# Self attention in half-group steps, with split operands in every product and the division on GpSimd

**Trace summary.** How to read it: one execution, slowest core, us unless ns; L and a number is a source line. 1 busy time by engine, 2 the same in 40 slices (tenths; PEclk the granted TensorE clock), 3 DMA queues, 4 the chain that set the end, 5 groups by cost and what they waited for, 6 DMA issues and landing times. The chain is left out here.

```text
span 2459.2 us, 39117 instructions
## 1 busy us (share of the span) xinstructions
PE 2317.8 (94%) x13576; PEld 1954.8 (79%) x13576; DVE 1445.0 (59%) x2889; ACT 1084.7 (44%) x2557; POOL 900.5 (37%) x907
## 2 busy tenths in 40 slices
PE   7999999999999999988999999889989879999977
PEld 5888888888888888866888888768868868888856
DVE  5566666666666666665666666642246445666644
ACT  4444444444444444445454455320024435556531
POOL 6333333332333333214344333132146235545432
PEclk9999999999999999998999999989989889999978
DMA  4111101111111110012111110021023021000010
GB/s 138 42 41 41 41 23 24 41 41 41 41 40 35 40 41 15 10 33 89 44 44 43 43 43 17 1 86 50 1 90 100 2 67 30 14 17 14 1 31 35
DMA packets 83902, 97.41 MB, mean 40 GB/s; under 512 B 9056, under 2 KB 60384, under 8 KB 83808
## 3 DMA queue, kind: packets, MB, share of 16 engines
q1 hardware_dynamic: 83808, 96.15, 12.9%
HBM read 89.84 MB, written 6.29 MB: 39 GB/s over the span
## 5 line engine op out<-in xcount | busy, mean ns | idle before, releaser
L107 PE MATMUL quad<-self_w_lo,self_hT_hi 128*128 128x512 f32 (+1 forms) x1024 | 352.9, 345 | 0.0
L109 PE MATMUL quad<-self_w_hi,self_hT_hi 128*128 128x512 f32 (+1 forms) x1024 | 346.1, 338 | 0.0
L108 PE MATMUL quad<-self_w_hi,self_hT_lo 128*128 128x512 f32 (+1 forms) x1024 | 345.5, 337 | 0.0
L392 POOL TENSOR_TENSOR self_ms<-self_ss,self_epsilon 128x4 f32<-128x4 f32 x128 | 69.2, 541 | 546.2 <-DVE self_ss L465 542.0
L108 PEld LDWEIGHTS quad<-self_w_hi,self_hT_lo 128*128 128x128 f32 x1024 | 194.9, 190 | 24.2
L107 PEld LDWEIGHTS quad<-self_w_lo,self_hT_hi 128*128 128x128 f32 x1024 | 194.8, 190 | 23.8
L109 PEld LDWEIGHTS quad<-self_w_hi,self_hT_hi 128*128 128x128 f32 x1024 | 194.5, 190 | 21.4
L543 ACT ACTIVATE self_sq<-self_tok 128x512 f32<-128x512 f32 x128 | 80.7, 631 | 291.0 <-DVE self_tok L458 291.0
L554 ACT ACTIVATE self_probs<-quad,self_nmax 128x256 f32<-128x256 f32 x256 | 121.6, 475 | 187.3 <-DVE self_nmax L474 187.3
L1522 POOL TENSOR_SCALAR latent_probs<-latent_probs,latent_rsum 128x320 f32<-128x320 f32 x128 | 137.3, 1085 | 171.8 <-DVE latent_rsum L1580 171.8
L458 DVE TENSOR_TENSOR self_tok<-quad,self_bias 128x512 f32<-128x512 f32 x128 | 88.0, 687 | 112.2 <-PE quad L109 112.2
(11 more groups left out here) (335 smaller groups left out, 6428.7 us busy)
## 6 DMA issues: line engine op xcount, KB each, us to landing
self_raw<-in_L_attn_Wq_dram SPq DMA_DIRECT2D x16, 512.0 KB, 3.8
self_raw<-in_L_attn_Wk_dram SPq DMA_DIRECT2D x16, 512.0 KB, 4.9
self_raw<-in_L_attn_Wv_dram SPq DMA_DIRECT2D x16, 512.0 KB, 5.8
self_raw_o<-in_L_attn_Wo_dram SPq DMA_DIRECT2D x16, 512.0 KB, 6.5
context_raw_q<-in_L_xattn_q_dram SPq DMA_DIRECT2D x8, 1024.0 KB, 5.4
context_raw_o<-in_L_xattn_o_dram SPq DMA_DIRECT2D x8, 1024.0 KB, 5.2
experts_raw<-in_L_experts_dram SPq DMA_DIRECT2D x8, 1024.0 KB, 5.3
latent_raw<-in_L_xattn_q_dram SPq DMA_DIRECT2D x4, 768.0 KB, 4.8
```

Source lines behind the costliest of these rows:

```text
L107: pe.matmul(out, a_hi, b_lo, start=start, stop=False)
L108: pe.matmul(out, a_lo, b_hi, start=False, stop=False)
L109: return pe.matmul(out, a_hi, b_hi, start=False, stop=stop)
```

**Starting point.**

| | before |
|---|---|
| median of 3 runs | 2464.68 us (2459.8 to 2466.05) |
| profiled execution | 2461.08 us, span 2459.2 us |
| granted clock, mean | 0.967 |
| TensorE busy | 2317.8 us (94%) |
| VectorE busy | 1445.0 us (59%) |
| ScalarE busy | 1084.7 us (44%) |
| GpSimd busy | 900.5 us (37%) |
| self attention | from the start to about 1100 us |

**Reference program.**

```python
q = rmsnorm(x @ Wq + bq, gq)      # over the 128 columns of a head
k = rmsnorm(x @ Wk + bk, gk)
v = x @ Wv + bv
scores = einsum('bnhd,bmhd->bhnm', q, k) / sqrt(128)
attn = softmax(scores, axis=-1)
x = x + einsum('bhnm,bmhd->bnhd', attn, v).reshape(b, n, H * HD) @ Wo + bo
```

**Patch.**

- A step is half a group: two heads and two of the four sequences (4 tiles, 8 score tiles of 128 x 256). There are 32 steps, in a software pipeline with three steps live at once (`new`, `cur`, `old`), each engine with its own listed order.
- The projections give keys and values together (512 columns), and queries turned (weights stationary, 512 tokens moving), so that queries need no transposes. The squares of the turned queries are summed by one-column matmuls against ones, and the query's 1/rms goes into the scale of the exponent and of the row maximum.
- Scores and weighted sums use `product` (three fp32r matmuls on `hi` and `lo` halves); `qT`, `kT`, `v` and `probsT` become pairs. The biases of queries and values are added per partition.
- The key normalisation and the division of the probabilities move from VectorE to GpSimd.
- `bo` shares memory with `raw_o`, so the first Wo load comes after all bias additions of the norm. Weights are split in smaller pieces.

```diff
-    UNITS = B * HPG * QC
+    STEPS = GROUPS * HALVES
+    TOKENS = T // HALVES
+    UNITS = TOKENS // SEQ * HPG * QC
-                def divide(k, s):
-                    dve.wait_ge(score_free, k * UNITS + s + 1 + RING)
-                    dve.reciprocal(rsum[:, s % 4:s % 4 + 1], sums[:, s % 4:s % 4 + 1]).then_inc(rsum_ready, 1)
-                    dve.wait_ge(rsum_ready, k * UNITS + s + 1)
-                    dve.tensor_scalar(probs[:, s % 4, :], probs[:, s % 4, :], rsum[:, s % 4:s % 4 + 1], None,
-                                      ALU.mult).then_inc(probs_ready, 1)
+                def divide(st, u):
+                    if st.live:
+                        pool.wait_ge(rsum_ready, st.n * UNITS + (u + 1))
+                        row = probs[:, u % 4, :]
+                        pool.tensor_tensor(row, row, rsum[:, u % 4:u % 4 + 1].broadcast_to([P, SEQ]), ALU.mult)\
+                            .then_inc(probs_ready, 1)
+                sp.wait_ge(core.bias_added, norm.biased + TC)
                 load_wo(0)
...
+                def out_weights_hi(st, i):
+                    if st.live:
...
+                        if piece == 0:
+                            act.wait_ge(raw_o_loaded, st.n * (16 // HALVES) + 16)
+                        act.copy(wo.hi[:, st.par, h, cols], raw_o[:, h, cols]).then_inc(wo_hi_ready, 1)
...
+                def phase(new, cur, old):
+                    probs_hi(old, 5)
+                    out_weights_hi(new, 0)
+                    out_weights_hi(new, 1)
...
+                    values_hi(new, 0)
...
-                    pe.matmul(core.score[s % 2][:, 0:SEQ], qT[:, par, h, t0:t0 + P],
-                              kT[:, par, h, b * SEQ:(b + 1) * SEQ], start=True, stop=True).then_inc(score_ready, 1)
+                        product(pe, core.score[u % 2][:, 0:SEQ], qT.hi[:, st.ring, head(u), at],
+                                qT.lo[:, st.ring, head(u), at], kT.hi[:, st.ring, head(u), keys],
+                                kT.lo[:, st.ring, head(u), keys], start=True, stop=True).then_inc(score_ready, 1)
...
+                        for c in range(CHUNKS):
+                            last = pe.matmul(core.turn[bank][:, c:c + 1], sq_q[:, at_chunk(c)], ones[:],
+                                             start=True, stop=True)
...
+                def phase(new, cur, old):
+                    scores(cur, 0)
+                    output(old, 1)
+                    weigh(old, 2)
+                    turn_keys(cur, 2)
+                    keys_values(new, 0, 0)
+                    turn_probs(old, 6)
+                    keys_values(new, 0, 1)
+                    scores(cur, 1)
+                    turn_keys(cur, 3)
+                    scores(cur, 2)
+                    keys_values(new, 1, 0)
+                    turn_probs(old, 7)
+                    keys_values(new, 1, 1)
+                    turn_probs(cur, 0)
+                    queries(new, 0, 0)
+                    weigh(old, 3)
+                    queries(new, 0, 1)
+                    scores(cur, 3)
+                    turn_probs(cur, 1)
+                    turn_keys(new, 0)
+                    output(old, 2)
+                    scores(cur, 4)
+                    scores(cur, 5)
+                    output(old, 3)
+                    turn_probs(cur, 2)
+                    weigh(cur, 0)
...
+                    output(cur, 0)
```

More of the change, by code:

```diff
@@ new lines, in self_attention, with __init__ @@
+    TURN_USES = [("k", 2, 1), ("p", 6, 2), ("k", 3, 1), ("p", 7, 2), ("p", 0, 1), ("p", 1, 1), ("k", 0, 0),
+                 ("p", 2, 1), ("k", 1, 0), ("q", 0, 0), ("p", 3, 1), ("q", 1, 0), ("p", 4, 1), ("p", 5, 1)]
+    class Step:
+        def __init__(self, n, four, lag):
+            self.phase, self.lag, self.n = n, lag, n - lag
+            self.live = not isinstance(n, int) or 0 <= n - lag < STEPS
+            self.ring = (four - lag) % 2
+            self.half = (four - lag) % HALVES
+            self.par = (four - lag) // HALVES % 2
+            self.group = (n - lag) // HALVES if isinstance(n, int) else None
@@ new lines, in uses_in, with use @@
+    def uses_in(uses, n):
+        return [(what, i) for what, i, lag in uses if 0 <= n - lag < STEPS]
+    def use(uses, what, i, step):
+        lag = next(l for w, j, l in uses if (w, j) == (what, i))
+        n = step.phase + (lag - step.lag)
+        if isinstance(n, int):
+            before = sum(len(uses_in(uses, p)) for p in range(n)) + uses_in(uses, n).index((what, i))
+            return before, before % 2
+        first = len(uses_in(uses, 0)) + len(uses_in(uses, 1)) - 2 * len(uses)
+        place = [u[:2] for u in uses].index((what, i))
+        return n * len(uses) + (first + place), (first + place) % 2
@@ L273, in self_attention @@
         raw_o_loaded = sem("raw_o_loaded")
-        bias_loaded = [sem(f"bias{i}_loaded") for i in range(2)]
+        bias_loaded = sem("bias_loaded")
         w_hi_ready = sem("w_hi_ready")
@@ L298, in self_attention, with phases, at @@
         w_dram = [io[n].rearrange("(k p) n -> p k n", p=P) for n in ("L0_attn_Wq", "L0_attn_Wk", "L0_attn_Wv")]
-        b_dram = [io[n].partition_broadcast(P) for n in ("L0_attn_bq", "L0_attn_bk", "L0_attn_bv")]
+        bk_dram = io["L0_attn_bk"].partition_broadcast(P)
         wo_dram = io["L0_attn_Wo"].rearrange("(n p) d -> p n d", p=P)
[L302 to L326, removed]
+        w_count = lambda g: KC + g * PIECES
+        o_count = lambda g: (g + 1) * O_PIECES
+        head = lambda u: u // QC % HPG
+        batch = lambda u: u // (QC * HPG)
+        chunk = lambda u: batch(u) * QC + u % QC
+        at_chunk = lambda c: slice(c * P, (c + 1) * P)
+        at_batch = lambda b: slice(b * SEQ, (b + 1) * SEQ)
+        def phases(engine, phase):
+            def at(n, four):
+                phase(*(Step(n, four, lag) for lag in range(3)))
+            for n in range(LOOP[0]):
+                at(n, n % 4)
+            with engine.Fori(0, (LOOP[1] - LOOP[0]) // 4) as i:
+                for j in range(4):
+                    at(i * 4 + (LOOP[0] + j), (LOOP[0] + j) % 4)
+            for n in range(LOOP[1], STEPS + 2):
+                at(n, n % 4)
         with nc.Block() as block:
@@ L379, in _ @@
                 pool.memset(epsilon[:], eps).then_inc(const_ready, 1)
[L380 to L402, removed]
@@ new lines, in query_rms, with weights_lo @@
+                def query_rms(st, h):
+                    if st.live:
+                        n, _ = use(TURN_USES, "q", h, st)
+                        pool.wait_ge(turn_free, n + 1 + RING)
+                        pool.tensor_tensor(rms_q[:, st.ring, h, :], ms_q[:, st.ring, h, :],
+                                           core.neg_half[:, 0:CHUNKS], ALU.pow).then_inc(rms_q_ready, 1)
+                def weights_lo(st, i):
+                    if st.live and (st.group is None or st.group + 1 < GROUPS):
+                        piece = st.half * (PIECES // HALVES) + i
+                        k, cols = piece // 2, slice(piece % 2 * PIECE, (piece % 2 + 1) * PIECE)
+                        pool.wait_ge(w_hi_ready, KC + st.n * (PIECES // HALVES) + (i + 1))
+                        pool.tensor_tensor(w.lo[:, 1 - st.par, k, cols], raw[:, k, cols],
+                                           w.hi[:, 1 - st.par, k, cols].bitcast(F32), ALU.subtract)\
+                            .then_inc(w_ready, 1)
@@ L404, in _ @@
                 norm.gpsimd(pool)
-                all_iterations(pool, iteration)
+                phases(pool, phase)
             @block.vector
@@ new lines, in exponent @@
+                def exponent(st, u):
+                    if st.live:
+                        act.wait_ge(nmax_ready, st.n * UNITS + (u + 1))
+                        act.activation(probs[:, u % 4, :], core.score[u % 2][:, 0:SEQ], ACT.Exp,
+                                       bias=nmax[:, u % 4:u % 4 + 1],
+                                       scale=rms_q[:, st.ring, head(u), chunk(u):chunk(u) + 1],
+                                       accum_out=sums[:, u % 4:u % 4 + 1]).then_inc(score_free, 1)
@@ L572, in _ @@
+                norm.scalar(act, first_w)
                 act.wait_ge(gain_ready, 1)
[L573 removed]
+                phases(act, phase)
             @block.tensor
             def _(pe):
[L577 to L589 removed]
@@ L616, in weigh @@
-                def weigh(k, u, par, project, attend):
-                    b, h, _ = unit(2 * u)
-                    n, _ = turn_use(k, ("probs", 2 * u + 1), project, attend)
-                    pe.wait_ge(turn_free, n + 1 + RING)
-                    pe.wait_ge(outp_free, k * OUTS + u + 1)
-                    for i in range(QC):
-                        last = pe.matmul(core.outp[u % 2][:, 0:SEQ], v[:, par, QC * b + i, h * P:(h + 1) * P],
-                                         probsT[:, u % 2, i, :], start=(i == 0), stop=(i == QC - 1))
-                    last.then_inc(outp_ready, 1)
@@ L627, in output @@
```

(108 more changed lines are left out.)

611 lines of the change are left out of this document (376 added, 235 removed).

**Predicted.** TensorE was taken to bound the attention stage: 2464.7 - 37 (less group work) + 10 (idle per phase) + 9 (Wo wait at the start) - 4 (half-sized steps at the end) = about 2443 us, range 2415 to 2480.

**After the run.** The kernel needs nearly the same time, 0.19% less.

| | before | after |
|---|---|---|
| median us (20 runs each) | 2463.64 | 2458.43 |
| lowest to highest | 2455.92 to 2466.57 | 2451.84 to 2464.17 |
| span of the profiled execution | 2459.2 us | 2454.2 us |
| TensorE busy | 2317.8 us (94%) | 2301.1 us (94%) |
| VectorE busy | 1445.0 us (59%) | 1400.6 us (57%) |

The ratio after to before is 0.9981, with a 95% interval of 0.9974 to 0.9989: some 5 us less. In the traces the changed stage gives only 1.7 us of that: the first statistics of the next stage's norm start at 1099.25 us before and at 1097.56 us after. The rest of this pair of traces lies in the stages behind, which were not changed. Here are their windows, before and then after.

A forecast was written before the change was run, and what follows sets the result against it.

The forecast's parts named there:

- the two ends: Start and tail of the attention stage: about +9 us waiting for Wo at the start, some 4 us given back at the end.
- TensorE bounds the stage, and the other engines stay under it: Attention stage: TensorE busy 398.91 of 400 us between 600 and 1000 us before; the other engines stay under its time.
- The busy times forecast for a group: Per group of two heads after the change: VectorE 44 us, ScalarE 42 us, GpSimd 47 us.
- The work of a group falls by 2.3 us, with 0.6 us of idle time against it, 27 us less in all: TensorE per two-head group: 65.5 to 63.2 us, about 37 us over 16 groups; 0.3 us idle per half-group phase, +10 us.
- the query sums: TensorE, each group: 16 one-column fp32 sums estimated at 0.15 us each, 2.4 us.
- At the start ScalarE waits for Wo, 9 us: Stage start: ScalarE's first loop instruction waits for Wo; TensorE fills two banks and then idles, about +9 us.
- GpSimd's eight bias additions: Stage start: Wo loads only after these additions on GpSimd, near 50 us, plus a load.
- The half-sized steps give back 4 us at the end: Stage end: the last attention without projections idles about 7 us; half-sized steps give back some 4 us.
- The strongest way to a slower time: In-order waits on GpSimd and VectorE idle TensorE 2 us in 32 phases: +64 not +10, 2497 us; slower overall 0.18.

**Why the prediction was right and wrong.**

The prediction was 2443 us, 22 us less than before; measured were 5 us less, of which the changed stage holds 1.5 us. The main cause of that small outcome: a real gain of about 21 us in the steady part of the stage, of which 7.5 us were lost at jumps of the instruction loops, 8.0 us by a late load of Wo at the start, and some 4 us more at the start and in the tail. (In the new kernel each engine goes through its list once for every half group, which is called a phase; most phases come from a loop with four of them in its body, which jumps back five times.) With that load issued at the start and the loops written out on all four engines the kernel took 2444.07 us, 0.9921 of the kernel before (0.9908 to 0.9934).

Of the 22 us forecast 20.5 are missing in the stage: 5.7 us because the steady gain is 21.3 and not 27, 7.5 us for the jumps, which the sum put at nothing, and 7.3 us at the two ends, 12.3 us instead of 5.

The account closes. From the first projection to the next stage it is 1072.3 us before and 1070.8 after. Take off 16 groups of 66.11 us before: 14.6 us are left for both ends. Take off 32 phases of 32.39 us and the 7.5 us of the jumps after: 26.8 us are left. So -21.3 + 7.5 + 12.3 = -1.5 us, which is the difference of the two. The other 3 us or so of the measured 5 lie in stages that were not changed; these took between 1351.1 and 1361.6 us in the eight traces of this study. Their length goes with the granted clock: its mean over these stages is 0.95 in the two shortest (1351.1, and 1356.6 in the trace after) and 0.94 in the other six, the trace before (1360.0) among them. Whether the change has a part in that is not shown.

**TensorE bounds the stage, and the other engines stay under it: right.** TensorE was busy 397.8 of 400 us in the middle. With the division of the probabilities back on VectorE a phase took the same 32.39 us and the stage ended 0.9 us later (kernel 2460.14 us, ratio 0.9996), so that part of the change, though its title names it, does not set the pace. The busy times forecast for a group, 44 us for VectorE, 42 for ScalarE and 47 for GpSimd, were too high: they came to about 39, 36 and 36 us; a division on GpSimd took 614 ns and not 0.8 us.

**The work of a group falls by 2.3 us, with 0.6 us of idle time against it, 27 us less in all: right in its cause, mis-sized.** The stage gained 21.3 us. The term that failed here is the query sums, put at 0.15 us each, a figure that no row showed: a matmul of one column in fp32 costs 0.23 us, nearly twice a 256-column fp32r matmul (0.12 us). That is 1.2 us more a group. The group before was 66.1 us and not the 65.5 that I added up, which gave 0.6 back, and the idle time for which I allowed 0.6 us a group did not come: apart from the jumps the phases are full. The 0.4 us that are left lie in paces that I had rounded. With the sums made by one fp32r matmul instead of the two instructions of fp32, a phase took 31.42 us and the kernel 2437.65 us.

**Five jumps of the loop, 7.5 us: missing from the prediction.** The sum treated each engine's list as one stream and put the jumps at nothing, without a reason. At the jump ScalarE stands 2.2 us and VectorE 2.7 us. The first instructions behind it are the copy and the `lo` half of turned probabilities, on which TensorE's next weighted sum waits. With the loop written out on ScalarE alone the five phases still took 33.72 to 34.01 us instead of 32.39 (kernel 2459.88 us, ratio 0.9995), as VectorE's pause stood beside it. With it written out on both, the kernel took 2451.94 us (ratio 0.9961), and the stretch from the third phase to the last 7.3 us less than in the new kernel as it stood. The Trainium skill describes such a pause in "Runtime: NRT & Kernel Launch", section "Instruction fetch mechanics": "Branching breaks sequential prefetch", and a taken branch to a target outside the two pages at hand has to fetch that page before execution goes on. The runs agree that there is a pause at the jump, of 2.2 and 2.7 us, and that it goes when the loop does; that the time goes into a fetch is not shown by itself, but the packets of one queue of instruction loads fell from 91 to 59 with the two loops written out.

The kernel before has such loops too, with a jump before every second group, and loses nothing: its groups last 66.09 to 66.13 us with a jump or without. This is the first instruction of a group on ScalarE in its trace, without a jump before it (139.84 us) and with one (205.94 us):

```profile
139.84 0.63 ACT L543 ACTIVATE self_sq<-self_tok 128x512 f32<-128x512 f32 x1 [5.79 <-DVE self_tok L458]
...
205.94 0.63 ACT L543 ACTIVATE self_sq<-self_tok 128x512 f32<-128x512 f32 x1 [5.79 <-DVE self_tok L458]
```

Both times ScalarE waits the same 5.79 us for VectorE, so a pause of 2 us would fit in unseen. In the rebuilt order no such rest stands before the first instruction, and the pause came out.

**At the start ScalarE waits for Wo, 9 us: right in the wait, wrong in its time.** It waited 11.4 us and TensorE 8.1 us; with the load issued at the start of the kernel the third phase came 8.0 us earlier and the kernel took 2452.78 us (ratio 0.9967). The prediction had GpSimd's eight bias additions end near 50 us. They ended at 35.7 us, and in the kernel before at 35.9: the GpSimd time read between 40 and 50 us was other work. TensorE had filled its two banks by 33.4 us, so a load after 50 us would have cost it more than twice as much; that 9 us came close is partly luck.

**The half-sized steps give back 4 us at the end: wrong.** TensorE's idle times in the last 45 us of the stage are about 6.1 us after and 5.7 before, as the last two steps still wait row by row. The last one, 1.08 us, comes after several others, and behind it the twelve matmuls of the output start every 0.43 us instead of 0.23, at the lower of the two clock levels (granted clock 0.50 from 1093 to 1094 us): 2.4 us more, which the kernel before did not pay. The remaining 1.5 us or so of the 12.3 were not traced to a wait. The timeline of TensorE after:

```profile
1088.96 0.39 PE L107 MATMUL outp<-self_probsT_lo,self_v_hi 128*128 128x256 f32 x1 [0.92 <-DVE self_probsT_lo L596]
...
1091.02 0.79 PE L107 MATMUL quad<-self_wo_lo,self_outT_hi 128*128 128x512 f32 x1 [1.08 <-DVE self_outT_lo L605]
1091.61 0.63 PE L108 MATMUL quad<-self_wo_hi,self_outT_lo 128*128 128x512 f32 x1
1092.03 0.63 PE L109 MATMUL quad<-self_wo_hi,self_outT_hi 128*128 128x512 f32 x1
```

With these sizes the sum is: -21.3 (not -27), +7.5 (not 0), +12.3 at the start and the end (not +5), -1.5 us in the stage.

**The strongest way to a slower time,** 2 us idle in each phase from waits on GpSimd and VectorE, did not come: away from the jumps TensorE has no idle time over 0.2 us in the phases between 120 and 1040 us.

**What to carry to other kernels.**

Where the first instruction behind a loop's jump waits for data anyway, the jump can be free; where the order is packed, look at what stands first behind the jump on each engine, keep it off the critical chain, or write the loop out on those engines together. Count an fp32 matmul with few columns by its instructions and not by its columns: a sum over partitions by a matmul of one column costs as much as a transpose twice over. A pipeline in smaller steps has more that must be there at its start; a shared buffer that delays one load stops the first engine in the chain, whatever the load is for. A wait that costs nothing, as ScalarE's 3.3 us for Wo in each group, still has a length at which it starts to cost: in the run with everything written out, above about 4 us.

**What the runs showed of the hardware.**

- A pause of 2.2 to 2.4 us on ScalarE and about 2.7 us on VectorE at the jump of a loop whose body is four phases long, each time, and none where the engine's list is written out.
- TensorE's loop jumped without a pause in the kernel after, and with 1.61 to 1.86 and 0.26 to 0.91 us of `issue` (time in which it waited for nothing that the profile shows) when only its sums were made shorter; the packets of one instruction queue rose from 66 to 111 with it.
- An fp32 matmul of one column, in two instructions, takes 0.23 us, an fp32r one of two columns 0.11 us, and a transpose of 128 columns 0.11 us: per instruction that is 0.11 us, from one column to 128, against 0.12 us for an fp32r one of 256 columns.
- Eight microseconds of TensorE without work at the start, from 33.4 to 41.5 us, went with a granted clock of 0.78 between 30 and 40 us and 0.71 between 40 and 50 us: ten matmuls at a pace of 0.43 us instead of 0.23.
- The same unchanged stages took 1351.1 to 1361.6 us in eight traces, the shortest at a mean granted clock of 0.95, the longest at 0.94.
